# The shared expert's stage written out, with turned router logits and roots taken for many tiles at once

### Which function is being tuned?

```python
x = x + _L1_gnn_ref(_layernorm(x, axis=-1), ...)
x = x + _L1_ffn_ref(_layernorm(x, axis=-1)[None], ...)[0]
...
router_logits = flat @ router_w + router_b           # 2500 x 1024 @ 1024 x 8
sh = jax.nn.gelu(flat @ sw1 + sb1, approximate=False) # 1024 -> 256
shared_out = (sh @ sw2 + sb2) / N_SHARED              # 256 -> 1024
...
return (shared_out + mixed).reshape(b, s, d)
```

### What was edited?

The stage's loop is written out in Python. The router's matrix is now the weight (high and low parts side by side, 16 columns) and the pair's 256 turned rows are streamed; the logits come out turned, are copied to `kept` by ScalarE, and are turned back for all tiles at the end. Roots are taken for tiles 0-1, 2-5, 6-11 and 12-19 at four steps. Sums and moments are made for three tiles a step, in steps 0 to 5, two in step 6. The normed rows come in step i+1, the turning and hidden product in step i+2, the output in step i+3. The hidden layer's Gelu and split are handed on in two halves. The rows of `x2` are loaded tile by tile into four buffers, ahead of the weights.

```diff
+SHARED_ROOTS = {1: (0, 2), 2: (2, 6), 4: (6, 12), 7: (12, NT)}
+SHARED_STATS = {0: (0, 1, 2), 1: (3, 4, 5), 2: (6, 7, 8), 3: (9, 10, 11), 4: (12, 13, 14), 5: (15, 16, 17), 6: (18, 19)}
...
 # TensorE
-                    for q in range(GT):
-                        tokens = slice(q * P, (q + 1) * P)
-                        mm = split_products(t, logit[:, q * EXPERTS:(q + 1) * EXPERTS],
-                                            lambda c: (hi[:, c, tokens], lo[:, c, tokens]),
-                                            lambda c: (rw_hi[:, c, :], rw_lo[:, c, :]), KD)
+                    for k in range(KD):
+                        t.matmul(logits[parts, 0:GT * P], rw_parts[:, k, :], hi[:, k, :], start=k == 0, stop=False)
+                        mm = t.matmul(logits[0:EXPERTS, 0:GT * P], rw_hi[:, k, :], lo[:, k, :], start=False, stop=k == KD - 1)
                     mm.then_inc(m.logit_ready, 1)
-            in_steps(pe, NT // GT, 2, body, lead=2)
...
+            for s in range(STEPS):
+                if s == STEPS - 1:
+                    pe.wait_ge(m.logit_kept, PAIRS)
+                    pe.wait_ge(m.lo_ready, NT)
+                    for n in range(NT):
+                        tr = t.transpose(turned[:, 0, n * 2 * EXPERTS:(n + 1) * 2 * EXPERTS],
+                                         kept[parts, n // GT, n % GT * P:(n % GT + 1) * P], g.ident[parts, parts])
+                    tr.then_inc(m.logits_turned, 1)
...
 # ScalarE
+            for s in range(STEPS):
+                if s in SHARED_ROOTS:
+                    first, last = SHARED_ROOTS[s]
+                    act.wait_ge(m.mv_ready, last)
+                    s_.activation(std[:, first:last], mv[:, first:last, 1], ACT.Sqrt, bias=g.eps[:, 0:1]).then_inc(m.std_ready, 1)
                 for q in range(GT):
-                    if item(1):
-                        high(item(1), q)
-                    it = item(0)
-                    if it:
-                        k = it.buf(2)
-                        act.wait_ge(m.mv_ready, it.i * GT + q + 1)
-                        s.activation(std[:, k, q:q + 1], mv[:, k, q, 1:2], ACT.Sqrt, bias=g.eps[:, 0:1]).then_inc(m.std_ready, 1)
+                    i = pair_of(s, 2)
+                    if i is not None:
+                        high(i, q)
+                    i = pair_of(s, 1)
+                    if i is not None:
+                        normed(i, q)
...
+                    for c in range(2):
+                        at_least(act, m.split_ready, 2 * (i - 1) + c + 1)
+                        s_.activation(act_out[:, c, :], hidden[:, c, :], ACT.Gelu, bias=bias1[:, c:c + 1]).then_inc(m.act_ready, 1)
+                    act.wait_ge(m.logit_ready, i + 1)
+                    s_.copy(kept[parts, i, :], logits[parts, 0:GT * P]).then_inc(m.logit_kept, 1)
...
 # VectorE
+                for q in range(GT):
+                    i = pair_of(s, 2)
+                    if i is not None:
+                        low(i, q)
+                    i = pair_of(s, 3)
+                    if i is not None:
+                        add(i, q)
+                for c in range(2):
+                    if stats_left:
+                        moments(stats_left.pop(0))
...
+                    i = pair_of(s, 2)
+                    if i is not None:
+                        split_hidden(i, c)
+                for n in stats_left:
+                    moments(n)
...
+            dve.wait_ge(m.logits_turned, 1)
+            turned_logits = turned[:, 0, 0:NT * 2 * EXPERTS].rearrange("p (t e) -> p t e", t=NT)
+            st.link(v.tensor_tensor(g.logits[:], turned_logits[:, :, 0:EXPERTS],
+                                    router_b[:].unsqueeze(1).to_broadcast([P, NT, EXPERTS]), ALU.add))
+            st.done(v.tensor_tensor(g.logits[:], g.logits[:], turned_logits[:, :, EXPERTS:2 * EXPERTS], ALU.add))
```

More of the change, by code:

```diff
@@ L1506, in stage_shared_expert @@
         w2_hi, w2_lo = sb("w2_hi", [P, 2, D], F32R), sb("w2_lo", [P, 2, D], F32R)
[L1507 to L1512, removed]
+        rw, rw_parts = sb("rw", [P, KD, EXPERTS]), sb("rw_parts", [P, KD, 2 * EXPERTS], F32R)
@@ L1513, in stage_shared_expert @@
+        rw_hi, rw_lo = rw_parts[:, :, 0:EXPERTS], rw_parts[:, :, EXPERTS:2 * EXPERTS]
+        bias1, bias2, router_b = sb("bias1", [P, 2]), sb("bias2", [P, D]), sb("router_b", [P, EXPERTS])
+        x2, rows, kept = sb("x2", [P, 4, D]), sb("rows", [P, 2, GT, D]), sb("kept", [P, NT // GT, GT * P])
+        raw_of = kept[:].rearrange("p i n -> p (i n)")[:, 0:GT * D], rows[:, 1].rearrange("p q d -> p (q d)")
         hi, lo = sb("hi", [P, KD, GT * P], F32R), sb("lo", [P, KD, GT * P], F32R)
-        act_out = sb("act_out", [P, 2 * GT * P])
+        act_out = sb("act_out", [P, 2, GT * P])
@@ L1515, in stage_shared_expert @@
         h_hi, h_lo = sb("h_hi", [P, 2, GT * P], F32R), sb("h_lo", [P, 2, GT * P], F32R)
         inverse = sb("inverse", [P, NT * HEADS])
-        stats, mv = sb("stats", [P, 2, GT, 2, 6]), sb("mv", [P, 2, GT, 2])
-        std, rstd, nmr = (sb(n, [P, 2, GT]) for n in ("std", "rstd", "nmr"))
+        stats, mv = sb("stats", [P, 2, 2, 6]), sb("mv", [P, NT, 2])
+        std, rstd, nmr = (sb(n, [P, NT]) for n in ("std", "rstd", "nmr"))
         turned, y = a.psum("s_turned", [P, 2, HALF]), a.psum("s_y", [P, GT, 2, HALF])
-        hidden, logit = a.psum("s_hidden", [P, HALF]), a.psum("s_logit", [P, HALF])
@@ L1521, in stage_shared_expert @@
[L1521 to L1526, removed]
+        hidden, logits = a.psum("s_hidden", [P, 2, GT * P]), a.psum("s_logits", [P, HALF])
+        parts = slice(0, 2 * EXPERTS)
@@ L1527, in stage_shared_expert @@
+        PAIRS = NT // GT
+        names = ("small_in w_high w_low v_done mv_ready std_ready rstd_ready rows_ready turned_ready hi_ready lo_ready "
+                 "hidden_ready act_ready split_ready y_ready y_added logit_ready logit_kept logits_turned x3_ready shifted").split()
         m = Named(**{n: a.sem(f"s_{n}") for n in names})
-        x2_in = [a.sem(f"s_x2_in{k}") for k in range(2)]
+        x2_in, raw_in = [a.sem(f"s_x2_in{k}") for k in range(4)], [a.sem(f"s_raw_in{k}") for k in range(2)]
@@ L1529, in stage_shared_expert, with pair_of @@
         rows_out, x_out = [a.sem(f"s_rows_out{k}") for k in range(2)], a.sem("s_x_out")
-        raw_in = [a.sem(f"s_raw_in{k}") for k in range(2)]
-        def x_tile(it, q):
-            return flat[:, bass.ds((it.i * GT + q) * D, D)]
+        def pair_of(s, lag):
+            return s - lag if 0 <= s - lag < PAIRS else None
+        STEPS = PAIRS + 3
         block = ctx.enter_context(nc.Block())
@@ L1568, in _ @@
-            in_steps(sp, NT // GT, 2, body, lead=2)
+            for s in range(STEPS):
+                for n in SHARED_STATS.get(s + 1, ()):
+                    load(n)
+                i = pair_of(s, 1)
+                if i is not None:
+                    sp.wait_ge(m.rows_ready, (i + 1) * GT)
+                    sp.dma_start(g.xn3[i * GT * P:(i + 1) * GT * P, :].rearrange("(q p) d -> p q d", p=P),
+                                 rows[:, i % 2]).then_inc(rows_out[i % 2], 16)
+                i = pair_of(s, 3)
+                if i is not None:
+                    sp.wait_ge(m.y_added, (i + 1) * GT)
+                    if i < PAIRS - 1:
+                        sp.dma_start(g.out[i * GT * P:(i + 1) * GT * P, :].rearrange("(q p) d -> p q d", p=P),
+                                     g.x_all[:, i * GT:(i + 1) * GT, :]).then_inc(x_out, 16)
+                    else:
+                        sp.dma_start(g.out[i * GT * P:i * GT * P + P, :], g.x_all[:, NT - GT, :]).then_inc(x_out, 16)
+                        sp.dma_start(g.out[i * GT * P + P:N_NODES, :], g.x_all[0:LAST, NT - 1, :]).then_inc(x_out, 16)
@@ L1588, in _ @@
             t = nc.tensor
-            pe.wait_ge(m.w_low, 3)
-            def body(item, b):
-                for q in range(GT):
[L1593 to L1615, removed]
-                        tokens = slice(q * P, (q + 1) * P)
-                        mm = split_products(t, logit[:, q * EXPERTS:(q + 1) * EXPERTS],
-                                            lambda c: (hi[:, c, tokens], lo[:, c, tokens]),
-                                            lambda c: (rw_hi[:, c, :], rw_lo[:, c, :]), KD)
@@ new lines, in turn, with output, h_part @@
+            def turn(i, q):
+                n = i * GT + q
+                pe.wait_ge(m.rows_ready, n + 1)
+                at_least(pe, m.lo_ready, n)
+                for c in range(KD):
+                    tr = t.transpose(turned[:, c // 4, (c % 4) * P:(c % 4 + 1) * P], rows[:, i % 2, q, c * P:(c + 1) * P],
+                                     g.ident[:])
+                tr.then_inc(m.turned_ready, 1)
+            def output(i, q):
+                at_least(pe, m.y_added, i * GT + q - 1)
+                def h_part(c):
+                    if q == 0:
+                        pe.wait_ge(m.split_ready, 2 * i + c + 1)
```

(172 more changed lines are left out.)

88 lines of the change are left out of this document (12 added, 76 removed).

### Where does the old version spend its time?

The page is one execution under the profiler, slowest core; times in us unless marked ns, Lnnn a source line. Parts: engine busy times, 40 slices in busy tenths (PEclk is TensorE's granted clock), DMA queues, the critical chain, the costliest instruction groups (busy, mean ns, idle before and its releaser), DMA issues. The chain is left out here.

```text
span 3368.4 us, 51550 instructions
## 1 busy us (share of the span) xinstructions
PE 2916.4 (87%) x14130; PEld 2292.0 (68%) x14130; DVE 2530.1 (75%) x5704; ACT 1571.0 (47%) x3051; POOL 1648.1 (49%) x1489
## 2 busy tenths in 40 slices
PE   2988959999997999988888999999995996499996
PEld 1777834444445779777666888888885885388785
DVE  6766859999997673377777999999996654467664
ACT  2545523333334534233333777777774331155553
POOL 2788526666663651677773544444442120033332
PEclk9999979999998985899999999999997887599999
DMA  4433269999991031111112787878875331499997
GB/s 146 121 78 81 71 250 344 350 349 352 348 336 50 25 121 31 28 21 25 24 21 70 251 261 261 261 260 260 263 257 163 113 137 60 162 265 285 283 283 172
DMA packets 218606, 609.65 MB, mean 181 GB/s; under 512 B 41883, under 2 KB 80146, under 8 KB 218334
## 3 DMA queue, kind: packets, MB, share of 16 engines
q0 software_dynamic: 135040, 429.23, 40.6%
q1 hardware_dynamic: 83422, 178.63, 15.4%
HBM read 522.69 MB, written 84.86 MB: 180 GB/s over the span
## 5 line engine op out<-in xcount | busy, mean ns | idle before, releaser
L627 POOL DMA_INDIRECT g_rows<-z_rows,edge_src x704 | 705.9, 1003 | 615.9 <-PE g_totals L1401 307.1
L1064 POOL DMA_INDIRECT shared<-el_rows,edge_src x352 | 336.1, 955 | 172.1 <-issue 107.0
L668 ACT ACTIVATE g_scaled_hi<-g_rows,edge_weight_sorted 128x1024 fp32r<-128x1024 f32 x176 | 202.7, 1151 | 371.2 <-DMA g_rows<-z_rows,edge_src 357.3
L682 PE MATMUL g_sums<-g_rows,g_share 128*128 128x512 f32 x704 | 333.2, 596 | 37.8 <-DMA g_rows<-z_rows,edge_src 37.8
L1394 PE MATMUL g_sums<-g_rows,g_share 128*128 128x256 f32 x1408 | 349.0, 391 | 0.0
L1346 ACT ACTIVATE g_scaled_hi<-g_rows,g_factor 128x256 fp32r<-128x256 f32 x704 | 299.9, 496 | 3.7 <-DMA g_rows<-z_rows,edge_src 1.6
L324 POOL DMA_INDIRECT edge_list<-payload,row_i x196 | 246.6, 1258 | 103.1 <-issue 58.0
L1470 DVE SCALAR_TENSOR_TENSOR g_scaled_lo<-g_rows,g_factor,g_scaled_hi 128x256 fp32r<-128x256 f32 x704 | 293.6, 480 | 1.5 <-ACT g_scaled_hi L1346 1.3
L1394 PEld LDWEIGHTS g_sums<-g_rows,g_share 128*128 128x128 f32 x1408 | 255.6, 192 | 27.6
L1249 DVE TENSOR_REDUCE t_largest<-t_masked 128x4 f32<-128x512 f32 x352 | 231.4, 685 | 49.0 <-PE t_masked L1131 42.5
L703 DVE SCALAR_TENSOR_TENSOR g_scaled_lo<-g_rows,edge_weight_sorted,g_scaled_hi 128x1024 fp32r<-128x1024 f32 x176 | 225.5, 1281 | 48.3 <-ACT g_scaled_hi L668 46.7
(11 more groups left out here) (386 smaller groups left out, 8082.4 us busy)
## 6 DMA issues: line engine op xcount, KB each, us to landing
e_raw<-in_L_ffn_rw_dram SPq DMA_DIRECT2D x56, 1024.0 KB, 7.2
g_rows<-z_rows,edge_src POOLq DMA_INDIRECT x704, 5.6
z_rows<-z_zout SPq DMA_DIRECT2D x20, 512.0 KB, 3.1
x_rows<-x_all SPq DMA_DIRECT2D x20, 512.0 KB, 2.6
z_rows<-t_zout SPq DMA_DIRECT2D x20, 512.0 KB, 2.7
s_x<-x_rows SPq DMA_DIRECT2D x10, 1024.0 KB, 8.9
xn_rows<-s_rows SPq DMA_DIRECT2D x10, 1024.0 KB, 4.1
z_x<-in_x_dram SPq DMA_DIRECT2D x19, 512.0 KB
```

The source lines that it names most:

```text
L627: pool.indirect_dma_start(out=r.rows[:, slot, :], out_offset=None, in_=table, in_offset=bass.IndirectOffsetOnAxis(ap=g.src[:, i * GT + q:i ...
L682: nc.tensor.matmul(sums[:, k, h, :], share[:, k, :], r.rows[:, k * GT, h * HALF:(h + 1) * HALF], start=True, stop=False)
L1064: pool.indirect_dma_start(out=g.edge_el[:, n, :], out_offset=None, in_=g.el, in_offset=bass.IndirectOffsetOnAxis(ap=g.src[:, n:n + 1], axi ...
```

### What were the times without the change?

| | |
|---|---|
| median of three runs | 3376.59 us (3375.28 to 3383.07) |
| profiled execution | 3370.22 us, span 3368.4 us |
| PE, DVE, ACT, POOL busy over the span | 87%, 75%, 47%, 49% |
| last operation of the graph stage starts | 2555.85 us |
| first and last `s_rows` | 2579.2, 2794.9 us |
| last add into `x_all` of the stage | 2830.56 us |
| first VectorE operation of the routing | 2841.43 us |
| table loads of ScalarE in the stage | 18, 1283 ns each |
| hidden matmuls of 256 columns at full clock | start 0.12 us apart |
| granted clock, 2604 to 2820 us | 0.79 to 0.86 |

### What happened to the run time?

The edit saved 1.6% of the run time.

The kernel took 3322.42 us (median of four runs, 3319.59 to 3328.95) against 3378.05 us for the kernel before in the same comparison: ratio 0.9836, 95% interval 0.9820 to 0.9852. That is 55.6 us less; 3315 us was forecast, with 3298 to 3338 us as the range.

The account below looks back on a forecast made before the run. TensorE was taken to bound the shared expert's stage, afterwards VectorE its first pairs; nine intervals fall from 214 to 149 us, 65 us less, the tail adds nothing, a few us go to bubbles: 3315 us, range 3298 to 3338 us.

Parts of the forecast that it names:

- TensorE is the limit: Shared expert's stage: TensorE sets the pace, busy 21.9 us of a 24 us stretch, with a pair taking 23.6 us.
- the nine intervals between pairs: Between hidden products in the shared expert's stage: 214 us falls to 149 us, 65 us less.
- the tail: End of the shared expert's stage: loses 3.4 us of logits, gains about 2.5 us of turned logits, nothing more.
- The logits' work on TensorE: Each pair in the shared expert's stage: 5.3 us of logits at full clock becomes 1.9 us with 16 matmuls.
- The clock would rise near 1.00: TensorE's granted clock in the shared expert's stage rises from 0.86 to near 1.00, worth about 3 us more a pair.
- Fewer table loads of ScalarE pay nothing by themselves: Shared expert's stage: 16 table loads go mostly away, but ScalarE waits for others anyway, so no gain by itself.
- VectorE binds the first pairs at 17.6 us: First pairs' steps, three tiles each: VectorE has 10.4 us of sums and moments plus 7.2 us of the rest.
- four of nine intervals take 18 us: Between hidden products in the shared expert's stage: four intervals cost about 18 us each, now 23.8 us.
- The late pairs at 15.4 us: After the first pairs TensorE binds at 15.2 to 15.5 us; five intervals take 15.4 us each.
- The start: Shared expert's stage: the first hidden product starts about when it does now, behind six tiles' moments and the first roots.

### Why was the prediction right, and where it was not?

The cause of the gain. The kernel before had two limits of nearly equal length in each pair, and the change took both away. One was TensorE: busy 21.9 of 24 us, with 48 narrow logit matmuls a pair that also brought its clock down; where it alone set the pace, pairs took 22.1 us on average. The other was a ring through the transfer queue: residual load, sums, roots, normed rows, stores, next load, 23.6 us long. With only the logits turned (the router's matrix as weight, the rows streamed), the kernel took 3360.9 us (0.37% less than before), since the ring held; with only the new order and early loads it took 3362.8 us (0.40% less), since TensorE held, without a gap. Both together gave 3322.4 us (1.64% less), and the turned logits with nothing but the residual load issued one pair earlier already 3333.6 us (1.23% less).

"TensorE is the limit": half true, and the step that failed in the reasoning. TensorE's busy share was read as proof that it alone bound the stage. The trace of the kernel before had the ring. These are the queue of SyncE (the last store of a pair, then the load of the next), VectorE's first sums of a pair, and a first hidden product on TensorE:

```profile
2700.63 0.38 SPq L1566 DMA_DIRECT2D out_dram<-x_all  x1
2701.62 0.67 SPq L1554 DMA_DIRECT2D s_x<-x_rows  x1
...
2725.85 0.38 SPq L1566 DMA_DIRECT2D out_dram<-x_all  x1
2726.43 1.10 SPq L1554 DMA_DIRECT2D s_x<-x_rows  x1
```

```profile
2735.55 1.67 DVE L1703 SCALAR_TENSOR_TENSOR x_all<-x_all,s_inverse,s_x 128x256 f32 x4 [1.21 <-DMA s_x<-x_rows]
```

```profile
2741.55 0.39 PE L165 MATMUL s_hidden<-s_hi,s_w_hi 128*128 128x256 f32 x1 [2.09 <-DVE s_lo L1686]
```

Each load of the residual stands right behind the stores of the pair before, VectorE waits for it, and TensorE in turn stands idle for 2.1 us until VectorE has made the low part. That the forecast of the time came out is luck in part, because the change also loads earlier, which the prediction never counted. For the turned logits alone, by the same mechanism, 3320 to 3335 us were expected, and 3360.9 us measured, 26 us more. Sizes made up for each other too: 61.6 us of gain were forecast and 55.6 us measured, but the nine intervals between pairs gave 47 us instead of 65 us and the tail 4.6 us instead of about 1 us.

The logits' work on TensorE, 1.9 us a pair instead of 5.3 us at full clock: right, in the trace 16 matmuls 0.12 us apart.

The clock would rise near 1.00: right for the last pairs (1.00 from 2704 to 2752 us), not for the earlier ones (0.86 to 1.00 between 2608 and 2704 us). It needed more than the turned logits. With the old logits in the new order it fell to 0.50 while TensorE had no gap at all; with the turned logits in the old order it fell to 0.50 behind a gap of 4.7 us in which TensorE waited for VectorE; with the turned logits and the load issued earlier it was 0.88 to 1.00. In the last five pairs of the new order the clock was worth some 4 us each where about 3 us were forecast: 22.5 us with the old logits and 15.3 us with the turned ones, of which 3.4 us are less work. The Trainium skill ("TensorE: Matmul & The Clock Gate", What's actually happening) says that a monitor of how busy the array has been chooses between 1.2 and 2.4 GHz. The fall behind the gap agrees with that; the other fell with TensorE busy 2.00 us in every piece of 2 us, so the busy time in the profile does not tell what the monitor counts.

Fewer table loads of ScalarE pay nothing by themselves: right for the kernel as a whole, as far as the noise allows. 12 of the 18 loads went (the prediction counts 16 loads, the trace 18). With roots taken by pair again, 18 loads instead of 6, the kernel took 3316.2 us, no slower than the 3322.4 us of the change. In three late intervals the load and the root did stand in the way, 0.8 us each; early intervals that were 7.5 us shorter in sum, for a reason that was not isolated, hide it.

VectorE binds the first pairs at 17.6 us, and four of nine intervals take 18 us: the term that was mis-sized. They took 22.5, 20.4, 22.7 and 23.7 us, 17 us more in all, and the whole of the nine came to 165.5 us instead of 149 us. Busy time was added up as if VectorE never waited. One part of the rest is GpSimd: when its bias add (2.4 us) fell together with VectorE's sums, both with two operands in SBUF, a tile's sums of 1.67 us took up to 4.3 us. With GpSimd's bias add left out, and so the bias missing from the output, the stage was 8.0 us shorter, 4.6 us of it in the intervals. The Trainium skill ("SBUF — State Buffer", Who interferes with whom) says that an instruction of VectorE with two SBUF inputs contends with one of GpSimd that reads SBUF, and that the lock on their shared ports is exclusive. The trace agrees, with sums that took 2.2 us longer beside an add of 2.39 us on GpSimd, and with VectorE's adds of the output product, whose second operand is in PSUM, at 1.21 to 1.22 us beside the same add.

The other part of the same 17 us is the order of the step: low part, hidden product, Gelu, split, and two tiles' sums in front of the next low part are one chain. With all sums moved ahead of the split the four intervals fell from 89.2 to 81.3 us, 6.1 of these 7.9 us in the first. About 72 us had been expected of four intervals, so 9 us are not covered by that move. In that run a cast of the hidden layer that takes 0.29 us alone took 2.10 us beside GpSimd's add, and VectorE waited 2.9 us for the output product; these account for it in part, which was read and not isolated. No kernel had both moves, without the bias add and with the sums first, so what the two give together is open.

The late pairs at 15.4 us: they took 14.9 us, and the fifth 16.8 us. The start was forecast unchanged and was (47.9 and 47.6 us). The tail was forecast 0.9 us shorter and was 4.6 us shorter: the old logits of the last pair ran for 7.3 us (2816.2 to 2823.5 us) ahead of the last outputs, not for 5.3 us, and the 20 small transposes that turn the new ones back took 1.4 us.

### What carries over to other kernels?

A share of 90% on one engine does not say that it alone sets the pace. Before a change that relieves it, follow each ring through the transfer queue too (load issued, rows used, store issued, next load issued): if its length equals the period, relieving the engine gives almost nothing until the load is issued earlier, and that is one line. When two limits are tied, test the halves and expect the sum of the halves to be far less than the whole.

Where an engine is to be loaded to 80% in a step, add up the chain of waits of that step rather than the busy times, and see which GpSimd operation can fall together with its operations on two SBUF operands.

### What did the runs show of the hardware?

A TensorE without a gap lost its full clock. In a run of 8 us of matmuls of eight columns, each behind a weight load of 128 columns, the granted clock fell from 1.00 to 0.50, and it stayed there for some 9 us, into the wide products behind. In the same order, the same logits as 16 streams of 256 columns kept it at 1.00 in the last pairs, where TensorE had no gap either.

A cast of 128x256 or 128x512 from SBUF to SBUF on VectorE also took longer beside GpSimd's add (2.10 us instead of 0.29 us, 1.95 us instead of 0.43 us), not only an operation with two inputs. The same section of the Trainium skill ("SBUF — State Buffer", Who interferes with whom) names copies and casts among what can take the shared ports.
